# Graph network kernel: one branch for all further rounds in place of three, and layer 3's closing products inside the block of the message pass

## The edit

One branch on `rounds` is left, after the first stage. All that follows is a function `layers`, which is written out twice: on the If side with the loops of further rounds, on the Else side without them. The second and third branches and their barriers are gone from the Else side. The function `finish` and its block are gone too: its instructions stand at the end of each engine's part in the block of the last message pass, its PSUM tiles are the banks `ps_p` of that pass, and TensorE waits there for the last addition to `agg_m`. The last message pass clears no semaphores. The addition of the bias `b2b` to `x`, before the first vector instruction of `finish`, now stands in `after_l1`, between the normalisation for layer 3 and the loop that splits its products. Names of tiles and semaphores get a number, since the code is written out twice.

```diff
@@ build @@
             with nc.Fori(1, rounds) as rnd:
                 pass_by_src(nc, g, rnd)
             keys_again(nc, g, 0)
+            layers(nc, g, rounds)
         with nc.Else():
             nc.all_engine_barrier()
-        g["cat2_t"] = sb("cat2_t", [2 * D, N_NODES])
...
+            layers(nc, g, None)
+
+
+def layers(nc, g, rounds):
...
+        g["cat2_t"], g["cat3_t"] = sb("cat2_t", [2 * D, N_NODES]), sb("cat3_t", [2 * D, N_NODES])
...
             after_l0(nc, g)
-            stream.close()
             neighbour_sums(nc, g)
-        with nc.If(rounds > 1):
+        if rounds is not None:
             with nc.Fori(1, rounds) as rnd:
                 keys_again(nc, g, rnd)
                 pass_by_dst(nc, g)
-            keys_again(nc, g, 0)
-        with nc.Else():
-            nc.all_engine_barrier()
         after_l1(nc, g)
-        pass_messages(nc, g, 0)
-        with nc.If(rounds > 1):
+        if rounds is not None:
             with nc.Fori(1, rounds) as rnd:
                 keys_again(nc, g, rnd)
                 key_rows(nc, g)
                 pass_messages(nc, g, rnd)
-        with nc.Else():
-            nc.all_engine_barrier()
-        finish(nc, g)
+            keys_again(nc, g, 0)
+            key_rows(nc, g)
+        pass_messages(nc, g, 0, True)
@@ pass_messages @@
+        end = end_tiles(nc, g, ctx, uid, ps_p) if last else None
...
                 load_messages(sp, g, f"msg{uid}", rnd, window, table, filled, freed, table_in, by_pool)
+                if last:
+                    store_out(sp, g, end)
...
                 lagged(dve, make, [(3, top)])
+                if last:
+                    scale_and_add(nc, dve, g, end)
...
                 lagged(pe, gather, [(5, scatter)])
+                if last:
+                    pe.wait_ge(added, NT + 1)
+                    last_products(nc, pe, g, end)
...
                     act.wait_ge(rows_in[i], 16 * NT + 16)
+                if last:
+                    last_relu(nc, act, g, end)
...
-        clear(nc, g["filled"] + rows_in + [table_in, freed, gone, compared, cast, gathered, msg_done, staged, added])
+        if not last:
+            clear(nc, g["filled"] + rows_in + [table_in, freed, gone, compared, cast, gathered, msg_done, staged, added])
@@ after_l1, the vector engine, between the normalisation for layer 3 and the loop that waits for made3 @@
+                nc.vector.tensor_tensor(x[:], x[:], on_nodes(w["b2b"], slice(0, NT)), ALU.add)
@@ in place of finish @@
+def end_tiles(nc, g, ctx, uid, ps_p):
+    e = {"hidden": ctx.enter_context(nc.sbuf_tensor(f"hidden3_{uid}", [2 * D, N_NODES], F32))[D:2 * D, :],
+         "ps_sum": ps_p[0:2], "ps_out": [t[0:NP, :].rearrange("p (k d) -> p k d", d=D) for t in ps_p[2:6]],
+         "inv": g["cat2_t"][D:2 * D, :], "h0": g["cat3_t"][D:2 * D, :]}
...
+def scale_and_add(nc, dve, g, e):
...
+    dve.wait_ge(g["inv_in"], 16)
+    for i, tiles in fours:
+        c = columns(tiles)
+        dve.wait_ge(e["summed"], i + 1)
+        nc.vector.tensor_tensor(hidden[:, c], e["ps_sum"][i % 2][D:2 * D, 0:len(tiles) * NP], e["inv"][:, c], ALU.mult).then_inc(e["scaled"], 1)
+        dve.wait_ge(e["scaled"], i + 1)
+        nc.vector.tensor_tensor(hidden[:, c], hidden[:, c], e["h0"][:, c], ALU.add).then_inc(e["added"], 1)
+        if i >= 4 and i % 2 == 0:
+            add_out((i - 4) // 2)
+    for b in range((len(fours) - 5) // 2 + 1, len(bank_tiles())):
+        add_out(b)
```

More of the change, by code:

```diff
@@ L177, in build, with sb, sem @@
             keys_again(nc, g, 0)
+            layers(nc, g, rounds)
         with nc.Else():
             nc.all_engine_barrier()
-        g["cat2_t"] = sb("cat2_t", [2 * D, N_NODES])
+            layers(nc, g, None)
+def layers(nc, g, rounds):
+    with ExitStack() as ctx:
+        uid = nc.next_id()
+        def sb(name, shape, dt=F32):
+            return ctx.enter_context(nc.sbuf_tensor(f"{name}_{uid}", shape, dt))
+        def sem(name):
+            return ctx.enter_context(nc.semaphore(f"{name}_{uid}"))
+        g["uid"], g["sem"], g["layers_ctx"] = uid, sem, ctx
+        g["cat2_t"], g["cat3_t"] = sb("cat2_t", [2 * D, N_NODES]), sb("cat3_t", [2 * D, N_NODES])
         g["agg_1"] = sb("agg_1", [NP, NT, D])
@@ L185, in build @@
         g["joined"], g["joined_b"] = sb("W1b_times_W2a", [2 * D, D]), sb("b1b_times_W2a", [2 * D, 1])
-        g["inv_in"] = ctx.enter_context(nc.semaphore("inv_in"))
+        g["inv_in"] = sem("inv_in")
         with ExitStack() as held:
-            g["count_ring"] = [held.enter_context(nc.sbuf_tensor(f"count_ring{i}", [PE_COLS, NW, PE_COLS], BF16)) for i in range(HELD)]
-            g["count_in"] = [ctx.enter_context(nc.semaphore(f"count_in{i}")) for i in range(HELD)]
+            g["count_ring"] = [held.enter_context(nc.sbuf_tensor(f"count_ring{i}_{uid}", [PE_COLS, NW, PE_COLS], BF16)) for i in range(HELD)]
+            g["count_in"] = [sem(f"count_in{i}") for i in range(HELD)]
             after_l0(nc, g)
-            stream.close()
             neighbour_sums(nc, g)
-        with nc.If(rounds > 1):
+        if rounds is not None:
             with nc.Fori(1, rounds) as rnd:
@@ L1332, in neighbour_sums @@
     with ExitStack() as ctx:
[L1333 to L1336, removed]
+        ps_sum = [ctx.enter_context(nc.psum_tensor(f"ps_near{i}_{g['uid']}", [PE_COLS, 512], F32)) for i in range(n_out)]
+        summed, emptied = (g["sem"](n) for n in ("near_summed", "near_emptied"))
+        chain = g["sem"]("near_chain")
+        k = key_tiles(nc, g, ctx, g["layers_ctx"])
         with nc.Block() as block:
@@ L1554, in load_messages, with pass_messages @@
                                  ).then_inc(filled[w // 2], 16)
-def pass_messages(nc, g, rnd):
+def pass_messages(nc, g, rnd, last=False):
     uid = nc.next_id()
@@ L1734, in banks @@
 def banks(nc, ctx, name, n, shape, dt=F32):
-    return [ctx.enter_context(nc.psum_tensor(f"{name}{i}", shape, dt)) for i in range(n)]
+    uid = nc.next_id()
+    return [ctx.enter_context(nc.psum_tensor(f"{name}{i}_{uid}", shape, dt)) for i in range(n)]
 def turn_group(nc, g, bank, src, width, tiles):
@@ L1774, in after_l0 @@
         sums_out, chain, sqrt_in, sqrt_out, e_folded, e_copied, e_times_w, e_emptied = (
-            g["ctx"].enter_context(nc.semaphore(n)) for n in (
+            g["sem"](n) for n in (
                 "l0_sums_out", "l0_chain", "l0_sqrt_in", "l0_sqrt_out", "e_folded", "e_copied", "e_times_w", "e_emptied"))
@@ L1840, in after_l1 @@
     agg, cnt, inv = g["agg_1"], g["cnt_dst"], g["stat"]
-    g["cat3_t"] = g["sb"]("cat3_t", [2 * D, N_NODES])
     h_t = g["cat3_t"][0:D, :]
@@ L1845, in sb @@
         def sb(name, shape, dt=F32):
-            return ctx.enter_context(nc.sbuf_tensor(name, shape, dt))
+            return ctx.enter_context(nc.sbuf_tensor(f"{name}_{g['uid']}", shape, dt))
         feat = sb("mean1_t", [2 * D, N_NODES])
@@ L1857, in after_l1 @@
         ps_out = banks(nc, ctx, "n_out", 4, [NP, BANK, D])
-        (means, turned, emptied, made1, normed2, dense_done, dense_used, made2, normed3, made3, chain, sqrt_in, sqrt_out) = (ctx.enter_context(nc.semaphore(n)) for n in (
+        (means, turned, emptied, made1, normed2, dense_done, dense_used, made2, normed3, made3, chain, sqrt_in, sqrt_out) = (g["sem"](n) for n in (
             "means", "n_turned", "n_emptied", "made1", "normed2", "dense_done", "dense_used", "made2", "normed3", "made3",
@@ L2002, in _ @@
                     empty_group(nc, h_t, ps_turn[(2 * n4 + i) % 2], tiles, ACT.Copy).then_inc(emptied, 1)
[L2005 to L2066, removed]
@@ new lines, in end_tiles, with columns @@
+def end_tiles(nc, g, ctx, uid, ps_p):
+    e = {"hidden": ctx.enter_context(nc.sbuf_tensor(f"hidden3_{uid}", [2 * D, N_NODES], F32))[D:2 * D, :],
+         "ps_sum": ps_p[0:2], "ps_out": [t[0:NP, :].rearrange("p (k d) -> p k d", d=D) for t in ps_p[2:6]],
+         "inv": g["cat2_t"][D:2 * D, :], "h0": g["cat3_t"][D:2 * D, :]}
+    for n in ("summed", "scaled", "added", "hid_done", "made", "ready", "stored"):
+        e[n] = ctx.enter_context(nc.semaphore(f"end_{n}_{uid}"))
+    return e
+def columns(tiles):
+    return slice(tiles[0] * NP, (tiles[-1] + 1) * NP)
@@ new lines, in scale_and_add, with add_out @@
+def scale_and_add(nc, dve, g, e):
+    x, hidden, fours = g["x"], e["hidden"], groups(GROUP)
+    def add_out(b):
+        t = bank_tiles()[b][1]
+        dve.wait_ge(e["made"], b + 1)
+        nc.vector.tensor_tensor(x[:, t, :], x[:, t, :], e["ps_out"][b][:, 0:t.stop - t.start, :], ALU.add).then_inc(e["ready"], 1)
+    dve.wait_ge(g["inv_in"], 16)
[9 more added lines that the diff above has]
+        add_out(b)
@@ new lines, in last_products @@
+def last_products(nc, pe, g, e):
+    fours, n4 = groups(GROUP), len(groups(GROUP))
+    for i in range(n4 + 2):
+        if i < n4:
+            if i >= 2:
+                pe.wait_ge(e["scaled"], i - 1)
+            tiles = fours[i][1]
```

(16 more changed lines are left out.)

## The program it belongs to

```python
edge_index = jnp.stack([src, dst])                      # 3,125 nodes, 103,125 edges, 64 features
h = relu(layernorm(x)); x = x + segment_sum(exp(-edge_weight)[:, None] * h[col], row)      # layer 0
h = relu(layernorm(x)); x = x + relu(mean_over_edges(h[src], dst) @ W + b)                 # layer 1
h = relu(layernorm(x)); x = x + relu(concat(h, segment_sum(edge_attr, row)) @ W1 + b1) @ W2 + b2   # layer 2
h = relu(layernorm(x))                                                                     # layer 3
msg = relu(concat(h[col], edge_attr) @ W1a + b1a) @ W1b + b1b
agg = segment_sum(msg, row) / max(counts, 1)
x = x + relu(concat(h, agg) @ W2a + b2a) @ W2b + b2b
```

## Baseline

| | us |
|---|---|
| time, median of 3 runs (lowest, highest) | 1987.02 (1985.37, 1999.68) |
| profiled execution, its own time | 1985.34 |
| profiled execution, span in the trace | 1983.7 |
| mean granted TensorE clock over the span | 0.878 of full |
| PE, DVE, ACT, POOL busy | 1642.6, 1261.3, 1066.3, 1111.1 |

### Profiler output for the unedited kernel

One profiled execution on the slowest core, in us unless ns is written; L12 is line 12 of the kernel. 1 busy time (PEld: TensorE's weight loads), 2 busy tenths in 40 slices (PEclk: granted clock), 3 DMA queues, 4 the chain that ended last, 5 costly groups with the idle time before them and its releaser, 6 DMA issues. The chain is left out here.

```text
span 1983.7 us, 57288 instructions
## 1 busy us (share of the span) xinstructions
PE 1642.6 (83%) x17793; PEld 1353.1 (68%) x17793; DVE 1261.3 (64%) x4369; ACT 1066.3 (54%) x2696; POOL 1111.1 (56%) x1006
## 2 busy tenths in 40 slices
PE   3783899988788888788888788879798689999996
PEld 0672677777677777676767677767496467777774
DVE  7445566756565656565556565656734678899884
ACT  0110677766566666666666666657401146666662
POOL 0577777787778787877788787872000022222220
PEclk8555799989899889898989999999896679999997
DMA  9125544544444444444445444443470089999993
GB/s 96 46 56 115 135 135 128 159 129 129 124 124 130 127 126 125 127 124 130 130 130 131 130 131 130 131 115 108 190 267 19 16 230 261 266 273 275 276 269 90
DMA packets 300954, 289.28 MB, mean 146 GB/s; under 512 B 114801, under 2 KB 253294, under 8 KB 300605
## 3 DMA queue, kind: packets, MB, share of 16 engines
q1 hardware_dynamic: 203311, 157.06, 31.2%
q0 software_dynamic: 73200, 68.11, 14.1%
q10 hardware_dynamic: 24221, 61.31, 10.3%
HBM read 206.00 MB, written 79.40 MB: 144 GB/s over the span
## 5 line engine op out<-in xcount | busy, mean ns | idle before, releaser
L677 POOL DMA_INDIRECT sorted_rows<-rowbuf,posbuf x825 | 1013.4, 1228 | 338.3 <-issue 301.6
L739 ACT ACTIVATE weighted<-one_hots,window 112x125 f32<-112x125 bf16 x1300 | 421.9, 399 | 202.2 <-DVE one_hots L1148 200.6
L1027 PE MATMUL ps_mat<-by_src,weighted 112*125 112x125 f32 x2600 | 384.2, 293 | 130.1 <-ACT by_src L741 122.4
L1027 PEld LDWEIGHTS ps_mat<-by_src,weighted 112*125 112x125 f32 x2600 | 332.0, 200 | 171.6 <-issue 88.9
L1697 POOL DMA_DIRECT2D window<-sorted_rows x150 | 82.6, 550 | 426.2 <-issue 226.6
L1671 ACT ACTIVATE by_src<-src_hot 112x500 f32<-112x500 bf16 x325 | 216.8, 674 | 136.1 <-PE ps_msg_t L1647 97.2
L909 DVE TENSOR_SCALAR_CACHE_REDUCE counts<-ps_mat 128x125 bf16<-128x125 f32 x650 | 161.1, 286 | 175.5 <-ACT mat L724 175.0
L1148 DVE TENSOR_TENSOR one_hots<-iota,keys_now 112x1000 bf16<-112x1000 f16 x325 | 219.5, 675 | 0.4
L741 ACT ACTIVATE by_src<-one_hots 112x500 f32<-112x500 bf16 x325 | 211.2, 650 | 0.0
L1647 PE MATMUL ps_msg_t<-by_src,msg 112*64 112x125 f32 x2600 | 211.2, 283 | 0.0
L1015 PE MATMUL ps_sums<-by_src,window 112*64 112x125 f32 x2600 | 206.2, 276 | 0.0
(11 more groups left out here) (271 smaller groups left out, 2114.3 us busy)
## 6 DMA issues: line engine op xcount, KB each, us to landing
window<-sorted_rows SPq DMA_DIRECT2D x650, 86.6 KB
window<-sorted_rows SPq DMA_DIRECT2D x500, 85.3 KB, 5.8
key_row<-key_rows ACTq DMA_DIRECT2D x77, 336.0 KB, 7.1
ea<-in_edge_attr_dram SPq DMA_DIRECT2D x75, 308.0 KB
count_ring<-counts SPq DMA_DIRECT2D x25, 832.0 KB, 6.8
sorted_rows<-rowbuf,posbuf POOLq DMA_INDIRECT x825
window<-sorted_rows POOLq DMA_DIRECT2D x150, 85.3 KB, 6.0
key_row<-key_rows ACTq DMA_DIRECT2D x26, 448.0 KB, 7.1
```

The source lines that it names most:

```text
L677: nc.gpsimd.indirect_dma_start(g["rows"], bass.IndirectOffsetOnAxis(ap=posbuf[j][:, t:t + 1], axis=0), rowbuf[j][:, t, :], None).then_inc( ...
L739: nc.scalar.activation(weighted[0:PW, r, e, :], hot[:, r, OF_DST, 0:NP, e], ACT.Copy, scale=window[:, f, i, e // 2, e % 2, EA_W + M_W:EA_W ...
L1027: nc.tensor.matmul(ps_mat[slot3(s)][0:NP, 0, w * NP:(w + 1) * NP], weighted[0:PW, r, 2 * w + j, :], by_src[:, r, 2 * w + j, :], start=j == ...
```

## On the chip

Run time went down by 0.56%.

The changed kernel takes 1976.16 us against 1987.02 us before (medians of 13 runs each). The ratio is 0.9944 with a 95% interval of 0.9925 to 0.9964, so it is faster by 11.1 us, with 7 to 15 us in the interval. The profiled execution took 1974.9 us, with a span of 1973.3 us against 1983.7 us.

A forecast was written before the change was run, and what follows sets the result against it. Seams between blocks, where every engine stands still, bound the changed stretches. 4.1 + 9.0 + 0.85 - 1.8 = 12.1 us, plus 1 us allowed for the dense stage's clock, took 1987.0 to 1974 us, range 1966 to 1983.

The forecast's parts named there:

- The branch behind the neighbour sums: Block end behind the neighbour sums: VectorE's idle 4.65 us falls to 0.55 us without the branch, 4.1 us saved.
- The seam behind the message pass: Last addition to agg_m to first closing product: of 9.26 us about 9.0 us go, a semaphore wait remains.
- The clock in the closing products: First two closing matmuls: without the seam TensorE's clock stays high, 1.90 us becomes 1.05 us, 0.85 us saved.
- The bias addition: New place before the loop starting at 1559.65: VectorE has no gap, so all 1.83 us land on the path.
- The clock in the dense stage: Dense stage: the shorter seam ahead may keep the clock high for some of it; 1 us allowed.
- The branch that is left costs what it did: Remaining branch: it jumps over far more code, yet its cost is assumed unchanged.
- The rival of the prediction: Longer jump and doubled code cost more instruction fetch, perhaps 9.26 us each at entry and exit: 1992 us.

## Afterwards

### Why the prediction was right in time, and where it missed

The prediction was 1974 us, within 1% of before; the kernel took 1976.16 us, against 1987.02 us. The main cause of the gain is that two branches on `rounds`, each with a barrier of all engines on its side taken, no longer stand on the path. All compute engines stood idle at each of them, though no further round was done. With the three branches made one, the rest written out twice behind it, and nothing else changed the kernel took 10.2 us less (7 to 13 us), and its trace shows 4.3 us gone ahead of the dense stage and 5.04 us behind the message pass. With all three branches kept, and the closing products and the bias addition placed as in the change, no difference was measured (0.9997, interval 0.9981 to 1.0012). What these moves add to the 10.2 us is seen in the trace, but the timed runs do not separate it from noise.

That the total came so near is in part luck. The savings were summed to 13.1 us with the 1 us allowed for the clock. In the trace the stretches where they were expected, the ends of blocks and the neighbour sums included, are 14.1 us shorter. The timed gain is 11.1 us: a lengthening elsewhere, which the sum did not hold and which is told in the last item below, took some of it back.

- *The branch behind the neighbour sums, 4.1 us.* Right: 4.33 us (4.65 to 0.32 us).
- *The seam behind the message pass, 9.0 us.* Right in sum: 9.21 us. The prediction left it as one lump. By the kernels that removed one part each it was 5.04 us of branch with its barrier, 1.74 us of semaphore clears with their barrier, and 2.4 us of block end and start.
- *The clock in the closing products, 0.85 us.* The mechanism was right and the term too small: 1.34 us. The granted clock was 1.00 of full (2.4 GHz) in their first 3.3 us, where it had been 0.50 (1.2 GHz). The prediction counted the first two matmuls alone, and the slow clock had held for more of them. It did not foresee that the clock would fall again at the end: it was 0.79 in the last 4 us, where the last 18 matmuls took 3.06 us and with the bias addition at the end 2.38 us. That fall cost next to nothing in all, as from the first closing product to the end there are 21.24 us in the one and 21.17 us in the other, and 22.98 us before.
- *The bias addition, 1.8 us lost.* Right: 1.74 us in the trace. With the addition put into the pass's block ahead of the closing products it cost nothing there, and the dense stage was 1.75 us shorter.
- *The clock in the dense stage, 1 us allowed.* 1.36 us in one profile of the changed kernel and 0.18 us in another. Before, the granted clock was 0.50 over the first 15.8 us of the stage. Now it was 1.00 in the first 3 us and 0.53 in the next 3 us, of which TensorE was busy for 2.10 and 3.00 us; in the second profile it was 0.76 and 0.50. The direction was right, and the size is not the same in each execution.
- *The branch that is left costs what it did.* Right: 5.34 and 5.17 us against 5.44 us, although twice the code stands behind it. The rival of the prediction, a second seam of 9 us at entry and exit, did not come: behind the last addition to x there are 6.96 us against 7.36 us. The Trainium skill says in "Runtime: NRT & Kernel Launch", section "Instruction fetch mechanics", that a taken branch whose target is not in the engine's current window of instructions has to wait for a fetch. The trace agrees with that much, since the cost came with each branch and did not grow with the code that was jumped over. How much of it is the fetch is not shown, as each branch was removed together with the barrier behind it. The barrier can hardly be the larger part: the end of a block, where all engines meet too, left VectorE idle for 0.33 to 0.55 us.
- *What the sum left out.* It took the message pass to keep its length. The pass was 4.05 us longer in the first profile of the changed kernel and 11 us longer in the second (365.3 and 372.7 us against 361.2 and 361.7 us). The trace puts this down to waits for the window transfers: VectorE's were 32.4 and 49.3 us against 28.1 and 21.0 us. The stretches other than first stage and pass are 14.1 and 14.8 us shorter, and the two comparisons measured 11.1 us (up to 14.9) and 10.5 us (up to 14.5). Of the other variants, five fell short in the same way, by 1.4 to 6.5 us. The one with a single branch, the clears and the closing products in their own block did not (10.9 us by its stretches, 10.2 us measured, a pass of 360.8 us). So the change probably lengthens the pass, by some 3 to 4 us as an estimate from 14.1 - 11.1 and 14.8 - 10.5. That is argued and not shown, since one program's pass moved by 7.5 us between two profiles, and what would make it longer is open. Leaving out the semaphore clears is not the sole cause, as with the clears put back the pass still lasted 369.4 us.

### What to carry to other kernels

Count the branches on the common path, also those whose side holds only a barrier: here each cost 4.3 to 5.0 us on all compute engines, as much as a small stage, and writing the rest of the program twice behind a single branch cost nothing at that branch or at the end. Move work into a block that is already open where a trace shows an engine waiting; an operation that ran for free beside slow matmuls can land on the path in its new place (1.74 us here), and VectorE's 4.38 us of idle time ahead of the closing products was the free place. Where a long loop scatters by 7 us between two profiles of one program, judge a change of 4 us by its seams in the trace, and say that the timed runs can't resolve it. Then add the seams up and hold the sum against the timed gain for every variant: here seven sums of eight were too high by 1.4 to 6.5 us, which one comparison alone would have hidden in its interval.

### What the runs showed of the hardware

- A branch on a register whose side taken holds only a barrier cost 4.3 to 5.0 us of idle time on all compute engines: 4.33 and 5.04 us where it was removed, 4.64 us where it was moved to. The instruction queues in the page of the profile moved fewer packets after the change. Before:

```profile
q8 instruction: 121, 1.98, 0.4%
q14 instruction: 101, 0.82, 0.1%
```

  and after (packets, MB, share of 16 engines):

```profile
q8 instruction: 118, 1.93, 0.4%
q14 instruction: 93, 0.76, 0.1%
```

- Clearing 26 semaphores on the sync engine, with the barrier behind it, cost 1.6 to 2.2 us (1.74, 2.15 and 1.62 us in three pairs of kernels).
- TensorE came back at 2.4 GHz (granted clock 1.00) from 1.02 and from 3.44 us without work and at 1.2 GHz (0.50) from 5.16, 8.06 and 10.21 us, each time behind the same loop.
- The message pass, the same instructions each time, lasted 360.8 to 373.5 us over ten profiles. VectorE waited for its windows for 28.1 us in the pass of 361.2 us and for 49.3 us in that of 372.7 us.
